# Four row scatters in flight: a rotation of four semaphores in a routed transformer block

## The chip, the cores and the metric

One core of a Trainium2 chip runs the whole program as one launch. The metric is device time in microseconds; of several runs the median is taken. The engines are TensorE (PE; its weight loads are listed as PEld), VectorE (DVE), ScalarE (ACT), GpSimd (POOL) and SyncE (SP, which only issues transfers and waits). DMA engines move data between HBM and the on-chip memory; an engine that issues a transfer goes on at once, and a semaphore tells of the landing.

## The reference

For x of shape (4, 1024, 256) it computes, per batch element, two modulated sublayers:

```python
h = layernorm(x) * (1 + ca) + sa
x = x + ga * attention(h)        # linear attention, rotary positions, 5-tap convolution of v, output gate
h = layernorm(x) * (1 + cb) + sb
x = x + gb * ffn(h)
```

The ffn routes each of the 4096 tokens to 6 of 32 experts:

```python
top_idx = top_k(softmax(h @ router.T) + bias, 6)
y_e = (silu(h @ gate_e) * (h @ up_e)) @ down_e         # width 128
out = sum over the token's 6 experts of weight_e * y_e + shared(h)
```

The shared expert, of width 256, is applied to every token.

## The kernel before

A front part treats the four batch elements (b = 0 to 3, 1024 tokens each, as 8 tiles of 128) in turn: normalisation, projections, attention, second normalisation, router, top 6. For each tile it makes the 128 rows that the experts will read: 256 values of h and 64 values of weights and places, 320 in all, 1280 bytes a row. They stand in one of two buffers, `hrows[b % 2]`, and the rows that they go to in `slots_i[b % 2]`.

POOL then scatters the rows into the HBM tensor `expert_rows`, sorted by expert. One scatter (`scatter_row`, the call at L563) sends the 128 rows of one tile to the places that they have for one of the 6 choices: 48 scatters for a batch element, 192 in all, of 160 KB each. All scatters of batch b add to the one semaphore `s_scat[b]`. POOL waits once for a batch's rows (`wait_rows`) and then issues its scatters one after another. Batches 0, 1 and 2 go out whole. Of batch 3 the first 16 go out at a few points where the shared expert has got so far, and the other 32 one after every third put of the expert stage.

Those who wait for a whole batch are:

- SP at L485, for batches 0 to 2, ahead of the first loads of expert rows (`load_blocks`, L478), and at L502, for batch 3, ahead of the second half's loads;
- ACT at L746, in `copy_rows`, and DVE at L1560, in `slots`, for the batch two before, whose buffer they write again.

SP also streams the weights of the 32 experts into on-chip memory (384 KB each, L443, L447, L452), in three pieces that wait for parts of the front to be done with that memory.

Meanwhile TensorE computes the shared expert on parts of the tokens (L905 gate and up, L934 down). Then comes the expert stage, 224 blocks of 128 rows, two blocks a step: SP loads them into a ring of 8, TensorE turns them (L1257), multiplies by gate and up (L1269) and by down (L1284), DVE weighs the result (L1808), and POOL puts the 128 result rows into `expert_outs` in token order (L594, a scatter of the same kind behind a wait for DVE). The first 112 blocks hold rows of batches 0 to 2 alone. Last, the planes of the 6 choices are read back, summed and stored.

Of the kernel before, what the change touches and what calls it, by code (L numbers as in the profile page):

```python
# [16 lines left out]
B, S, D = 4, 1024, 256  # L17
# [4 lines left out]
TILES = S // P  # L22
# [11 lines left out]
E, I, TOPK = 32, 128, 6  # L34
# [20 lines left out]
BY_PE = [[4, 5] if n in (0, 4) else [3, 4, 5] for n in range(8)]  # L55
BY_DVE = [[k for k in range(TOPK) if k not in by_pe] for by_pe in BY_PE]
EVERY = 3
LAPS = 2
UNROLL = LAPS * BUF
DUO = 2  # L60
# [22 lines left out]
FIRST_UNIT = FULL // UNROLL - len(UNITS)  # L83
UNIT_LOADS = FIRST_UNIT * LAPS


def adaln_block_kernel(nc, x, w_q, w_k, w_v, w_g, w_o, lepe_w, lepe_b, w_router, e_bias, w_experts,
                       w_sg, w_su, w_sd, c_t, w_mod, rope_dim, consts, rank_consts, out):
    ctx = ExitStack()
    with ctx:  # L90
# [6 lines left out]
        def sem(name):  # L97
            return ctx.enter_context(nc.semaphore(name))
# [184 lines left out]
        s_x_first, s_x_rest = [sem(f"s_x_first_in{hf}") for hf in range(HALVES)], sem("s_x_rest_in")  # L283
        s_w_gates, s_xhat_v = sem("s_gates_in"), sem("s_xhat_by_vector")
        s_stored = sem("s_padding_block_and_h2_stored")
        s_scat = [sem(f"s_rows_scattered{b}") for b in range(B)]
        s_pad = sem("s_padding_written")
        s_wall = sem("s_experts_in")
        s_shared_in = sem("s_shared_weights_in")
# [69 lines left out]
        def rounds(engine, body):  # L359
            body(0, True, False, True)  # L360
            for b in range(1, B - 1):
                body(b, True, True, True)
            body(B - 1, True, True, False)
            body(B, False, True, False)

        def out_banks(hf):

            return ps_kv[:] if hf else ps_wide[:, 0]

        def row_bank(p):  # L370

            return ps_narrow[:, 1 if p in (0, 3) else 0]
# [7 lines left out]
        def unit_at(p):  # L380

            n = p // DUOS_OF - FIRST_UNIT
            return n if 0 <= n < len(UNITS) else None
# [6 lines left out]
        def _(sp):  # L390
# [77 lines left out]
            def load_blocks(g, first_round):  # L468
                at_rows = nc.values_load_multi_w_load_instructions(
                    table[0:1, 1, g * BUF:(g + 1) * BUF], engines=(SP,), min_val=0, max_val=E * REGION,  # L470
                    skip_runtime_bounds_check_because="rows are kept within the padding block when the table is made")[1]
                for u in range(BUF):
                    j = g * BUF + u
                    at_row = at_rows[u]
                    if not first_round and u % DUO == 0:

                        sp.wait_ge(s_meta, (j - BUF) // DUO + 1)
                    sp.dma_start(xb[:, u, :], rows[bass.ds(at_row, P), :]).then_inc(s_xb[u], 16)  # L478
# [3 lines left out]
            first_padded = HALFWAY - -(-E // PADS)  # L482
            sp.wait_ge(s_table, 1)
            for b in range(B - 1):
                sp.wait_ge(s_scat[b], 16 * TILES * TOPK)  # L485
            load_blocks(0, True)
            for g in range(1, HALFWAY):
                load_blocks(g, False)
# [10 lines left out]

            sp.wait_ge(s_table, 3)  # L500
            sp.wait_ge(s_pad, 16 * E)
            sp.wait_ge(s_scat[B - 1], 16 * TILES * TOPK)  # L502
            load_blocks(HALFWAY, False)
            written = []

            def load_ahead(u):

                sp.dma_start(xb_end[:, u, :], rows[bass.ds(first_row_of(BLOCKS - BUF + u), P), :]).then_inc(s_xb_end[u], 16)
                for n in range(2 * u, 2 * u + 2):
                    written.append(sp.value_load(put_at[0:1, 1, n:n + 1], min_val=16 * HALFWAY // LAPS, max_val=16 * ROUNDS // LAPS))  # L510

# [41 lines left out]
            for u in range(UNROLL):  # L553
                sp.wait_ge(s_put[u], 16 * ROUNDS // LAPS)

        @block.gpsimd
        def _(pool):
            last_row = nc.gpsimd.to_reg(E * REGION - 1)
            last_out = nc.gpsimd.to_reg(OUT_ROWS - 1)

            def scatter_row(b, n):
                t, k = n // TOPK, n % TOPK
                nc.gpsimd.indirect_dma_start(rows, bass.IndirectOffsetOnAxis(ap=slots_i[b % 2][:, t, k:k + 1], axis=0),  # L563
                                             hrows[b % 2][:, t, :], None, bounds_check=last_row,
                                             oob_is_err=True).then_inc(s_scat[b], 16)

            def scatter_rows(b, first, end):
                for n in range(first, end):
                    scatter_row(b, n)

            def wait_rows(b):
                pool.wait_ge(s_slot, b + 2)
                pool.wait_ge(s_hrow, 1 + (b + 1) * PAIRS)

            for b in range(B - 1):
                wait_rows(b)
                scatter_rows(b, 0, TILES * TOPK)
            wait_rows(B - 1)
            scatter_rows(B - 1, 0, 3)
            pool.wait_ge(s_sd, BEFORE - 1)  # L580
            scatter_rows(B - 1, 3, 6)
            pool.wait_ge(s_su, BEFORE)
            scatter_rows(B - 1, 6, 9)
            pool.wait_ge(s_sd, BEFORE)
            scatter_rows(B - 1, 9, 11)
            pool.wait_ge(s_gu, 1)
            scatter_rows(B - 1, 11, 14)
            pool.wait_ge(s_gu, 2)
            scatter_rows(B - 1, 14, AHEAD)

            for j in range(BLOCKS):
                u = j % UNROLL
                pool.wait_ge(s_yc, j + 1)
                nc.gpsimd.indirect_dma_start(outs, bass.IndirectOffsetOnAxis(ap=meta_i[:, j % METAS, 1:2], axis=0),  # L594
                                             yb[j % OUTS], None, bounds_check=last_out,
                                             oob_is_err=False).then_inc(s_put[u], 16)
                n = AHEAD + j // EVERY
                if j % EVERY == EVERY - 1 and n < TILES * TOPK:
                    scatter_row(B - 1, n)

        @block.scalar
        def _(act):
# [77 lines left out]
            def body(b, front, back, follows):  # L680
# [32 lines left out]
                a = b - 1  # L713
# [29 lines left out]
                def copy_rows(p):  # L743

                    if p == 0 and a >= 2:
                        act.wait_ge(s_scat[a - 2], 16 * TILES * TOPK)  # L746
                    act.wait_ge(s_rowt, a * PAIRS + p + 1)
                    nc.scalar.copy(hrows[a % 2][:, 2 * p:2 * p + 2, 0:D],
                                   row_bank(p).rearrange("p (t d) -> p t d", d=D)).then_inc(s_hrow, 1)
# [34 lines left out]
                if back:  # L784
                    exponentials()
                    copy_rows(0)
                    copy_rows(1)
                if follows:
                    first_norm(b + 1)
                if back:  # L790
                    copy_rows(2)
# [8 lines left out]
                if follows:  # L800
# [5 lines left out]
                    copy_h1(b + 1, 3)  # L806

            rounds(act, body)

            for i in range(2, BEFORE):  # L810
# [61 lines left out]
        def _(pe):  # L872
# [101 lines left out]
            def body(b, front, back, follows):  # L974
# [211 lines left out]
                if front:  # L1186
# [51 lines left out]
                    if tabled:  # L1238
                        pe.wait_ge(s_hrow, 1 + a * PAIRS + PAIRS)
                        count(0, ps_narrow[:, 1])  # L1240

            rounds(pe, body)


# [140 lines left out]
        def _(dve):  # L1385
# [3 lines left out]
            def link(ins):  # L1389

                ins.then_inc(s_link, 1)
                linked[0] += 1
                dve.wait_ge(s_link, linked[0])
# [83 lines left out]
            def body(b, front, back, follows):  # L1477
                a = b - 1
# [77 lines left out]
                def slots():  # L1556


                    if a >= 2:
                        dve.wait_ge(s_scat[a - 2], 16 * TILES * TOPK)  # L1560
                    slot_i = slots_i[a % 2]
                    link(v.tensor_reduce(seen_here[:], mask.rearrange("p t e -> p e t"), AX_X, ALU.add))
                    v.tensor_tensor(seen[:], seen[:], seen_here[:], ALU.add)
                    for t in range(TILES):
                        last = v.max(slot8[:, t, :], comb[:, t, :])
                    link(last)
                    v.tensor_scalar(slot_i[:, :, 0:TOPK], slot8[:, :, 0:TOPK], -1.0, None, ALU.add)

                    link(v.tensor_tensor(comb, prob, mask, ALU.mult))
                    link(v.tensor_reduce(psm, comb, AX_X, ALU.add))  # L1570
# [133 lines left out]
                else:  # L1704
# [9 lines left out]
                    take_ranks()  # L1714
                    shared_mid(2)
                    slots()
                    rows_of_slots()
                if front:
                    close_o(0)
                    close_o(1)  # L1720
                    if hurry:
                        slots()
                    add_o(0)
                    if hurry:
                        rows_of_slots()
                    if tabled:
                        count_blocks(0, ps_narrow[:, 1])
                    add_o(1)
                    if tabled:
                        compare_blocks(0, ps_narrow[:, 1])  # L1730
# [37 lines left out]
            def make_table(late_half, ps):  # L1768
# [8 lines left out]
                v.tensor_scalar(table[:, 1, to], tab_f[:, 2, :], float(E * REGION), None, ALU.min).then_inc(s_table, 1)  # L1777

            rounds(dve, body)

            def middle(p):
# [53 lines left out]
            for p in range(DUOS):  # L1835
# [7 lines left out]
                at, n = p % DUOS_OF, unit_at(p)  # L1843
# [114 lines left out]
```

## Time and profile before

| | |
|---|---|
| time, median of 3 runs | 754.67 us (754.16 to 755.56) |
| the profiled execution: its time | 754.35 us |
| its span, first to last instruction | 752.5 us |
| mean granted TensorE clock | 0.995 |
| busy: PE, DVE, ACT, POOL | 714.4, 475.0, 392.7, 410.7 us |
| scatters of L563 | 192, 1004 ns each in the mean |
| puts of L594 | 224, 972 ns each in the mean |

Times in the profile are microseconds from the first instruction. A busy share is an average over stages; what a change is worth is read from the stage in which it acts and from what waits there. The landing of a transfer is counted from the start of the instruction that issued it, and the profile has it only for some of the scatters.

### The profile page before, as it was taken

How to read it: one execution, taken by the hardware profiler on the slowest of the kernel's cores; microseconds unless marked ns; L12 is line 12 of the kernel's file. 1: busy time of each engine (PE TensorE's matmuls, PEld its weight loads, DVE VectorE, ACT ScalarE, POOL GpSimd, SP SyncE). 2: the span in 40 equal slices, each digit the busy share in tenths (PEclk: the TensorE clock that was granted, in tenths of full speed). 3: DMA queues.
4: the chain of work that ended last, by engine and by line, in shares of the span. 5: the costliest groups of instructions: out<-in, count | busy, mean ns of one | idle time of the engine just before them, and what ended most of it. 6: DMA issues, size and time to landing. Idle time of an engine off the chain costs nothing.

```text
span 752.5 us, 13386 instructions
## 1 busy us (share of the span) xinstructions
PE 714.4 (95%) x4366; PEld 585.6 (78%) x4366; DVE 475.0 (63%) x1212; ACT 392.7 (52%) x930; POOL 410.7 (55%) x420
## 2 busy tenths in 40 slices
PE   4998999999998999989999999999999999999993
PEld 4666678577677566579999999998999999998451
DVE  3887889799899627335555444444444444446998
ACT  6476755865571553036665665554656565653000
POOL 0000000677777777777777777777666566666100
PEclk9999999999999999999999999999999999999997
DMA  8510010243343999366777778657765666579995
GB/s 325 175 66 0 1 57 1 96 182 120 128 181 122 383 411 363 131 234 221 252 253 252 260 254 284 221 180 230 223 205 172 194 213 197 188 247 390 400 411 188
DMA packets 82748, 158.30 MB, mean 210 GB/s; under 512 B 14446, under 2 KB 55667, under 8 KB 82424
## 3 DMA queue, kind: packets, MB, share of 16 engines
q1 hardware_dynamic: 58472, 96.60, 38.5%
q0 software_dynamic: 19968, 56.67, 20.2%
q10 hardware_dynamic: 4240, 4.19, 1.6%
q8 instruction: 35, 0.57, 0.3%
q14 instruction: 33, 0.27, 0.1%
HBM read 88.02 MB, written 73.57 MB: 215 GB/s over the span
## 4 chain that ended last, share of the span: by engine, by line
PE 60%; POOL 20%; DVE 9%; issue 7%; DMA 2%; ACT 1%; SPq 0%; DVEq 0%; POOLq 0%
POOL expert_rows L563 19%; PE ps_wide L1269 17%; PE ps_wide L1284 12%; PE ps_kv L1269 9%; PE ps_narrow L1257 6%; PE ps_wide L1029 3%; PE ps_wide L1022 2%; PE ps_kv L1365 1%; DVE arena L1859 1%; PE ps_narrow L1365 1%; DVE arena L1598 1%; PE ps_kv L1197 1%; PE ps_kv L1029 1%; PE ps_wide L905 1%; PE ps_narrow L981 1%
## 5 line engine op out<-in xcount | busy, mean ns | idle before, releaser
L563 POOL DMA_INDIRECT expert_rows<-arena,slot_i x192 | 192.7, 1004 | 192.0 <-DVE arena L1584 133.8
L594 POOL DMA_INDIRECT expert_outs<-arena,meta x224 | 217.7, 972 | 95.6 <-DVE arena L1808 52.4
L834 ACT COPY arena<-arena 128x512 f32 x224 | 127.4, 615 | 140.6 <-PE ps_narrow L1257 140.6
L1808 DVE TENSOR_SCALAR arena<-ps_wide,meta 128x256 f32<-128x256 f32 x224 | 98.1, 479 | 120.4 <-PE ps_wide L1284 119.3
L1269 PEld LDWEIGHTS ps_wide<-arena 128*128 128x128 f32 x1200 | 145.5, 192 | 3.9 <-issue 0.2
L1269 PE MATMUL ps_wide<-arena 128*128 128x128 f32 x1200 | 146.3, 275 | 0.0
L1284 PE MATMUL ps_wide<-arena 128*128 x448 | 115.3, 380 | 1.0 <-DVE arena L1784 0.5
L1284 PEld LDWEIGHTS ps_wide<-arena 128*128 128x128 f32 x448 | 76.5, 190 | 7.4 <-issue 1.6
L1269 PEld LDWEIGHTS ps_kv<-arena 128*128 128x128 f32 x592 | 71.8, 192 | 1.9
L1269 PE MATMUL ps_kv<-arena 128*128 128x128 f32 x592 | 72.2, 275 | 0.0
L817 ACT COPY arena<-ps_narrow 128x512 f32<-128x512 f32 x112 | 64.6, 577 | 10.3 <-PE ps_narrow L1257 10.3
L1257 PE MATMUL ps_narrow<-cst,arena 128*128 128x128 f32 x448 | 67.7, 273 | 1.8 <-DMA arena<-expert_rows 1.8
L1257 PEld LDWEIGHTS ps_narrow<-cst,arena 128*128 128x128 f32 x448 | 52.7, 142 | 2.7 <-DMA arena<-expert_rows 1.7
L1784 DVE TENSOR_TENSOR arena<-arena,ps_wide 128x256 f32<-128x256 f32 x75 | 31.6, 421 | 35.8 <-ACT arena L825 35.8
L1029 PE MATMUL ps_wide<-arena 128*128 128x512 f32 x104 | 47.2, 596 | 0.5 <-ACT arena L697 0.5
L905 PE MATMUL ps_wide<-arena 128*128 128x512 f32 x96 | 42.9, 596 | 0.0
L1797 DVE TENSOR_SCALAR meta<-arena 128x2 uint32 x224 | 30.7, 197 | 15.0 <-issue 15.0
L1029 PEld LDWEIGHTS ps_wide<-arena 128*128 128x128 f32 x104 | 19.6, 193 | 20.4 <-issue 19.3
L654 ACT ACTIVATE arena<-x,arena 128x256 f32<-128x256 f32 x56 | 28.3, 590 | 12.2 <-DVE arena L1409 12.2
L905 PEld LDWEIGHTS ps_wide<-arena 128*128 128x128 f32 x96 | 17.9, 190 | 20.0 <-issue 19.8
L613 ACT ACTIVATE arena<-ps_wide 128x1024 f32<-128x1024 f32 x7 | 7.1, 1020 | 48.0 <-PE ps_wide L905 48.0
L825 ACT ACTIVATE arena<-ps_wide 128x256 f32<-128x256 f32 x75 | 28.9, 385 | 2.3 <-PE ps_wide L1284 2.3
(244 smaller groups left out, 1049.8 us busy)
## 6 DMA issues: line engine op xcount, KB each, us to landing
arena<-expert_rows SPq DMA_DIRECT2D x224, 160.0 KB, 2.7
arena<-expert_outs SPq DMA_DIRECT2D x48, 512.0 KB, 12.2
arena<-w_experts SPq DMA_DIRECT2D x32, 384.0 KB
expert_rows<-pad_row SPq DMA_DIRECT2D x33, 160.0 KB, 4.7
expert_outs<-arena,meta POOLq DMA_INDIRECT x224, 3.2
out<-x ACTq DMA_DIRECT2D x7, 512.0 KB, 11.1
x<-x SPq DMA_DIRECT2D x3, 1024.0 KB, 10.9
h_cols<-arena SPq DMA_DIRECT2D x6, 512.0 KB, 3.6
```

Source lines behind the costliest of these rows:

```text
L563: nc.gpsimd.indirect_dma_start(rows, bass.IndirectOffsetOnAxis(ap=slots_i[b % 2][:, t, k:k + 1], axis=0), hrows[b % 2][:, t, :], None, bou ...
L594: nc.gpsimd.indirect_dma_start(outs, bass.IndirectOffsetOnAxis(ap=meta_i[:, j % METAS, 1:2], axis=0), yb[j % OUTS], None, bounds_check=las ...
L817: nc.scalar.copy(xbt[:, p % 2, :], ps_narrow[:, p % 2]).then_inc(s_xbc, 1)
L834: last = nc.scalar.copy(wgu[:, j % 4:j % 4 + 1, :], wall[:, bass.ds(expert[j], 1), 0:DOWN])
L905: last = mm(ps_wide[:, slot, m], w[:, c, m * P:(m + 1) * P], shared_cols[i][c], start=(c == 0), stop=(c == C - 1))
L1029: last = mm(banks[:, m], w[:, c, m * P:(m + 1) * P], rhs[:, c, hf * HALF:(hf + 1) * HALF], start=(c == 0), stop=(c == C - 1))
L1257: last = nc.tensor.transpose(ps_narrow[:, p % 2, (i * C + c) * P:(i * C + c + 1) * P], rows_in[:, u, c * P:(c + 1) * P], ident)
L1269: last = mm(bank[:, (half * DUO + i) * P:(half * DUO + i + 1) * P], wgu[:, (p * DUO + i) % 4, first:first + I], xbt[:, p % 2, (i * C + c) ...
L1284: last = mm(ps_wide[:, 1, p % 2, i * D:(i + 1) * D], hid[:, p % 2, i * P:(i + 1) * P], wall[:, bass.ds(expert[j], 1), DOWN:DOWN + D], star ...
L1784: v.tensor_tensor(hid[:, p % 2, :], hid[:, p % 2, :], gate_up_bank(p)[:, DUO * P:2 * DUO * P], ALU.mult).then_inc(s_hm, 1)
L1797: last = v.tensor_scalar(meta_i[:, j % METAS, :], rows_in[:, j % BUF, bass.ds(expert[j] * 2 + D, 2)].bitcast(U32), 0, None, ALU.bitwise_or)
L1808: v.tensor_scalar(yb[j % OUTS], ps_wide[:, 1, p % 2, j % DUO * D:(j % DUO + 1) * D], meta[:, j % METAS, 0:1], None, ALU.mult).then_inc(s_y ...
```

## The change

Four semaphores take the place of the four that counted a batch each. The scatters are numbered through all batches (`nth`), number `nth` adds to semaphore `nth % 4`, and from the fifth on each one first waits until the fourth before it has landed. Who waited for a whole batch now waits for all four semaphores, each at 12 landings a batch.

```diff
+FLIGHT = 4
+LANDINGS = TILES * TOPK // FLIGHT
...
-        s_scat = [sem(f"s_rows_scattered{b}") for b in range(B)]
+        s_scat = [sem(f"s_rows_scattered{i}") for i in range(FLIGHT)]
...
+        def wait_scattered(engine, b):
+
+            for i in range(FLIGHT):
+                engine.wait_ge(s_scat[i], 16 * LANDINGS * (b + 1))
...
             for b in range(B - 1):
-                sp.wait_ge(s_scat[b], 16 * TILES * TOPK)
+                wait_scattered(sp, b)
             load_blocks(0, True)
...
-            sp.wait_ge(s_scat[B - 1], 16 * TILES * TOPK)
+            wait_scattered(sp, B - 1)
             load_blocks(HALFWAY, False)
...
             def scatter_row(b, n):
                 t, k = n // TOPK, n % TOPK
+                nth = b * TILES * TOPK + n
+                if nth >= FLIGHT:
+                    pool.wait_ge(s_scat[nth % FLIGHT], 16 * (nth // FLIGHT))
                 nc.gpsimd.indirect_dma_start(rows, bass.IndirectOffsetOnAxis(ap=slots_i[b % 2][:, t, k:k + 1], axis=0),
                                              hrows[b % 2][:, t, :], None, bounds_check=last_row,
-                                             oob_is_err=True).then_inc(s_scat[b], 16)
+                                             oob_is_err=True).then_inc(s_scat[nth % FLIGHT], 16)
...
                     if p == 0 and a >= 2:
-                        act.wait_ge(s_scat[a - 2], 16 * TILES * TOPK)
+                        wait_scattered(act, a - 2)
...
                     if a >= 2:
-                        dve.wait_ge(s_scat[a - 2], 16 * TILES * TOPK)
+                        wait_scattered(dve, a - 2)
```

## Rows read from the trace of the kernel before

**Rows 1.** Page: chain by line; group L1808, busy us, mean ns, idle before.

```profile
POOL expert_rows L563 19%; PE ps_wide L1269 17%; PE ps_wide L1284 12%; PE ps_kv L1269 9%; PE ps_narrow L1257 6%; PE ps_wide L1029 3%; PE ps_wide L1022 2%; PE ps_kv L1365 1%; DVE arena L1859 1%; PE ps_narrow L1365 1%; DVE arena L1598 1%; PE ps_kv L1197 1%; PE ps_kv L1029 1%; PE ps_wide L905 1%; PE ps_narrow L981 1%
...
L1808 DVE TENSOR_SCALAR arena<-ps_wide,meta 128x256 f32<-128x256 f32 x224 | 98.1, 479 | 120.4 <-PE ps_wide L1284 119.3
```

**Rows 2.** Timeline of POOL: start us, us, line, operation, count, idle before and releaser.

```profile
134.22 1.13 POOL L563 DMA_INDIRECT expert_rows<-arena,slot_i  x1 [133.77 <-DVE arena L1584]
...
322.57 0.97 POOL L563 DMA_INDIRECT expert_rows<-arena,slot_i  x1 [0.30 <-issue]
```

**Rows 3.** Waits of POOL: us in total, times, longest us.

```profile
POOL expert_rows L563 <- issue: 58.2, 191, 0.3
...
POOL expert_outs L594 <- issue: 43.2, 140, 0.8
```

**Rows 4.** Chain in order of time, 318 to 345 us: start us, us, what.

```profile
325.07 0.03 SPq L485
325.10 0.04 issue
...
332.16 0.78 PE ps_narrow L1257 x4
```

**Rows 5.** Timeline of PE, 322 to 333 us.

```profile
327.25 3.72 PE L934 MATMUL ps_kv<-arena 128*128 128x256 f32 x16 [1.39 <-DVE arena L1467]
330.81 0.60 PE L1257 MATMUL ps_narrow<-cst,arena 128*128 128x128 f32 x4
332.16 0.78 PE L1257 MATMUL ps_narrow<-cst,arena 128*128 128x128 f32 x4 [0.75 <-DMA arena<-expert_rows]
```

**Rows 6.** Timeline of PE, 508 to 516 us.

```profile
512.47 0.44 PE L1257 MATMUL ps_narrow<-cst,arena 128*128 128x128 f32 x2 [0.74 <-DMA arena<-expert_rows]
513.24 0.44 PE L1257 MATMUL ps_narrow<-cst,arena 128*128 128x128 f32 x2 [0.33 <-DMA arena<-expert_rows]
```

**Rows 7.** Timeline of all engines, 538 to 542 us.

```profile
540.02 0.88 DVE L1808 TENSOR_SCALAR arena<-ps_wide,meta 128x256 f32<-128x256 f32 x2 [1.35 <-PE ps_wide L1284]
...
540.78 0.97 POOL L594 DMA_INDIRECT expert_outs<-arena,meta  x1 [0.84 <-DVE arena L1808]
```

**Rows 8.** Scatters of L563 from 134 to 243 us: landing after issue.

```profile
DMA to landing us min/median/max: 2.5/2.5/4.5
```

**Rows 9.** Scatters of L563 from 248 to 262 us: durations ns, starts, landing after issue.

```profile
L563 POOL DMA_INDIRECT expert_rows<-arena,slot_i x11: 969/973/974, 248.1 to 260.9; - x11
...
DMA to landing us min/median/max: 5.6/5.8/6.5
```

**Rows 10.** Windows: us, busy us of PE, PEld, DVE, ACT, POOL, clock, DMA share, GB/s.

```profile
245.00:255.00 10.00, 8.48 (x37) 6.45 (x36) 9.19 (x26) 1.82 (x10) 7.56 (x9) 1.00 1.00 369
...
290.00:300.00 10.00, 10.00 (x37) 5.97 (x37) 6.83 (x22) 1.02 (x1) 7.56 (x9) 1.00 1.00 360
300.00:323.00 23.00, 23.00 (x75) 13.96 (x74) 8.99 (x10) 3.11 (x4) 17.51 (x19) 1.00 0.37 134
```

**Rows 11.** Timelines of ACT at 283 us and of DVE at 298 us.

```profile
283.09 1.05 ACT L748 COPY arena<-ps_narrow 128x512 f32<-128x512 f32 x2
...
297.79 0.19 DVE L1567 TENSOR_SCALAR slot_i<-arena 128x48 uint32<-128x48 f32 x1
```

**Rows 12.** Windows at the end, columns as in rows 10.

```profile
741.00:744.60 3.60, 0.00 (x0) 0.00 (x0) 3.55 (x3) 0.00 (x0) 0.00 (x0) 1.00 0.40 137
744.70:752.50 7.80, 0.00 (x0) 0.00 (x0) 5.08 (x6) 0.00 (x0) 0.00 (x0) 0.50 0.20 69
```

**Rows 13.** Chain in order of time, at the start.

```profile
12.89 1.97 PE ps_narrow L981 x8
15.22 1.98 PE ps_narrow L981 x8
```

**Rows 14.** Timeline of all engines, 340 to 345 us.

```profile
340.52 0.88 DVE L1808 TENSOR_SCALAR arena<-ps_wide,meta 128x256 f32<-128x256 f32 x2 [0.37 <-PE ps_wide L1284]
...
344.28 0.97 POOL L594 DMA_INDIRECT expert_outs<-arena,meta  x1 [0.30 <-DVE arena L1808]
```

## The prediction

> **What bounds the kernel now.** I read the chain of work that ended last first, because it says which engine a delay would have to hit. By line [rows 1], the largest entry is not a TensorE line: 19% of the span is POOL at L563, the row scatters. The timeline of POOL shows why [rows 2]: from 134.22 us the scatters of batches 0, 1 and 2 stand one behind the other, 144 of them, the last issued at 322.57. The waits of POOL [rows 3] confirm that nothing holds them: 191 of the 192 scatters have only the engine's own issue time in front of them, 58.2 us in total or 0.30 each. With 0.97 for the instruction, a scatter costs 1.28 us, four cost 5.11. So the pace is that of issue, and landings are not looked at before the last of a batch.
>
> The chain in order of time [rows 4] shows what hangs on the 144th. SP waits at L485 until its landing at 325.07, reads the table (L469), loads rows, and TensorE turns the second pair of blocks at 332.16. TensorE's own timeline [rows 5] says how much room there is: its shared-expert work (L934) ends at about 330.8, the first turn follows at once, and the second waits 0.75 us for a load. Scatters and TensorE arrive together, so a later 144th scatter is a later expert stage, almost one for one. Behind it POOL goes on without a pause (48 more scatters, puts of L594 between them), and at L502 SP waits for the 192nd, where TensorE waits again, 0.74 and 0.33 us [rows 6].
>
> **The change, part by part.** *The satisfied wait.* Every scatter but the first four gets a wait. What a wait that is already met costs on POOL can be read off the puts, which have one each: their 140 gaps are 43.2 us, 0.31 each, against 0.30 for the scatters without [rows 3]. I take nothing. The other bound is a wait as an instruction of its own, as SP's L485 is: 0.03 plus 0.04 of issue [rows 4], 0.07 on 140 scatters or 9.8 us. The put is the same kind of instruction on the same engine, so it decides.
>
> *Where the wait is met late.* After a wait that did end late, POOL starts a fixed time behind the releaser: the first half of the L1808 pair of 540.02 ends at about 540.50 (0.48 for one, 0.88 for two that overlap), and the put starts at 540.78 [rows 1, 7], so 0.28 later. A scatter may then start when the fourth before it has landed, plus 0.28. Against the undisturbed 5.11 this bites when a landing takes over 4.83 us.
>
> Up to 243 us no landing does: 2.5 at the median, 4.5 at most [rows 8]. Here the change does nothing. While the expert weights stream in it bites: of the 11 scatters issued from 248 to 261 the landings are 5.6, 5.8 and 6.5 us (least, median, most) [rows 9]. The profile tells no landings behind that, so I carry 5.8 for as long as the cause lasts. The cause is seen in the DMA share: 1.00 in 245 to 255 and still 1.00 in 290 to 300 (1.00 to 1.03 in all six stretches), then 0.37 [rows 10]. That is 56 us, counted from 244.
>
> In this stretch four scatters take 5.8 + 0.28 = 6.08 us and not 5.11. Of 44 scatters 56 x (1 - 5.11 / 6.08) = 8.9 us of progress is lost, about seven scatters. They have to be issued afterwards, at 1.28 us each, so the 144th lands 8.9 us later.
>
> Bounds of this term: if the landing comes down to 4.83 with fewer in flight, nothing is lost. If it goes up to the 6.5 of rows 9, 56 x (1 - 5.11 / 6.78) = 13.8. I take 8.9 because the landings stay between 5.6 and 6.5 while the issue goes on at a constant rate. A backlog of the scatters' own would grow.
>
> The Trainium skill, "DMA: Bandwidth & Descriptors", section "Anatomy of one DMA", gives a GpSimd transfer about 2.0 us plus its bytes over 436 GB/s. For the 160 KB of a scatter that is an estimate of 2.4 us; by it no wait would bite and the time would stay at 754.7. Rows 8 agree with it (2.5), rows 9 do not (5.8), and the measurement decides. The Trainium skill, section "Queues, rings and completion order" of "DMA: Bandwidth & Descriptors", says that a semaphore's increment lands only after every earlier write of that DMA engine, whatever queue it came from. By that the weights hold the landing up and not the scatters' own number, which gives 764.7 and not 754.7; no run here shows the mechanism itself.
>
> *What else waits.* Three queues wait for a batch with four waits where one stood. The last scatter of each batch uses the fourth semaphore, waited for last, so nothing is left to do behind it. ACT (L746) and DVE (L1560) wait for batch 1 before they reuse its buffers. Its last scatter is issued at 260.9 [rows 9], lands 5.8 later and by the share of the stretch then past some 3 us after that, near 270; ACT copies at 283.09 and DVE writes the slots at 297.79 [rows 11]. Covered by over 12 us. In batch 3's interleaved part the fourth scatter back is twelve puts older, so its wait is always met.
>
> *The clock.* TensorE will now stand idle for about 9 us at 331, where it waited 0.75. After its last matmul, which ends at about 741, the granted clock stays 1.00 until 744.6 and is then 0.50 [rows 12], 2.4 to 1.2 GHz. The new gap is longer than that stretch, so I expect the fall in it. What it costs is bounded by nothing and by the start of the kernel: the first full-size turns come at 12.89 and are still slow at 15.22 and until 17.2, eight in 1.98 us [rows 13], where four take 0.60 at full clock [rows 5]. That is 4.3 us at half speed, 2.2 lost. I take that row. At 512 TensorE waits 1.07 us for loads in all [rows 6], which swallows as much, and 1.1 stays. POOL does not feel it: its first put starts at 344.28, 3.3 us after the L1808 that it needs (340.52 plus 0.48) [rows 14].
>
> **Sum.** The profiled execution took 754.35 us: 754.35 + 8.9 + 1.1 = 764.35. It lies 0.3 below the median of the runs, so 764.7.
>
> **The rivals.**
> *The landing shrinks.* In the weights' stretch 5.8 / 1.28 = 4.5 scatters are in flight. If their own number makes the landing long, four in flight bring it down, and from 4.83 us on no wait bites: 754.7, not slower. For it speaks that the fall needed is only 17%. Against it speak the level landings of rows 9 and that at the same rate it is 2.5 when the engines are free [rows 8].
> *Landings as at the start, everywhere.* If the long landings belong to one disturbed moment, the price of rows 8 holds: 754.7. This is where the Trainium skill's estimate of 2.4 us would lead. The six stretches at full DMA share speak against it.
> *The landing grows.* If the weights take what the scatters leave, it could be 6.5 or more for all: 13.8 + 1.1, 769.6; with no cover at 512, 770.7.
> *The wait is an instruction of its own.* 9.8 us more on the same chain: 774.5. The puts speak against it.
>
> **How the numbers follow.** The forecast has 0.74, the shrinking landing 0.10, the short landing everywhere 0.03, the growing one 0.09, the separate instruction 0.04. A measurement of this kernel can tell about 0.2%, 1.5 us, from no change. Slower holds 0.74 + 0.09 + 0.04 = 0.87. Of the shrinking landing I give 0.03 to faster, since something that keeps the queue shorter could help the loads beside it, and 0.07 to same, which with the 0.03 makes 0.10. The low end is a landing of 5.15 and no price for the clock (56 x (1 - 5.11 / 5.43) = 3.3): 758.0. The high end is 6.5 with the clock's whole price, 770.7, so the growing landing lies inside. The likeliest case alone, landings of 5.3 to 6.3, has 759.4 to 769.4.
>
> **What would show it.** Up to 243 us the scatters should stand as before, 1.28 us apart. From 244 to 300 every fourth gap of POOL before L563 should be near 1.3 us and not 0.30 and be put down to a landing; sum about 9 us. The 144th scatter should come near 331.5, SP's L485 end near 334, TensorE show an idle gap of about 9 us before L1257, and the granted clock a fall there and a return after the restart. From then on all should be shifted alike, with less waiting at the 192nd. I am wrong if the landings in the stretch are under 4.83 us, if the gap of met waits is over 0.30, or if TensorE's gap is much shorter than POOL's loss.

## The result, and the profile after

The changed kernel takes 764.76 us (median of 6 runs, 763.89 to 765.6) against 755.21 before, timed beside it (6 runs, 754.16 to 755.81): 1.0127 times as long, 95% interval 1.0114 to 1.014. The profiled execution took 764.5 us (span 762.7, mean granted clock 0.987). A second series gave 1.0131 [1.0114, 1.0147]; its profile (764.37) is called the second profile below. The forecast was 764.7, slower.

In the changed kernel the scatter is L573 (its wait L572, the batch wait of the others L371), the put L604, the table read L476, `load_blocks` L485, the turn L1267, gate and up L1279, down L1294, shared down L944. The page, from the chain by line and from its groups (busy us, mean ns, idle before):

```profile
PE ps_wide L1279 18%; POOL expert_rows L573 15%; PE ps_wide L1294 13%; PE ps_kv L1279 9%; DMA expert_rows<-arena,slot_i 7%; PE ps_narrow L1267 6%; PE ps_wide L1039 3%; PE ps_wide L1032 2%; PE ps_kv L1375 1%; DVE arena L1869 1%; PE ps_narrow L1375 1%; DVE arena L1608 1%; PE ps_kv L1207 1%; PE ps_kv L1303 1%; PE ps_wide L915 1%
...
L573 POOL DMA_INDIRECT expert_rows<-arena,slot_i x192 | 192.7, 1003 | 202.2 <-DVE arena L1594 134.4
```

The scatter itself is not slower (1003 ns against 1004). Against [rows 1], landings of scatters now stand in the chain. The waits of POOL after the change (us in total, times, longest) show how much:

```profile
POOL expert_rows L573 <- issue: 50.9, 167, 0.3
...
POOL expert_rows L573 <- DMA expert_rows<-arena,slot_i: 16.8, 24, 2.0
```

Of [rows 3], 24 scatters now stand behind a landing. The 16.8 us is not the loss: 24 gaps of 0.30 would be there without any wait, which leaves 9.6. Some of the 24 are gaps of 0.30 that a landing merely coincided with.

Where they lie is seen in the timeline of POOL after the change (start us, us, idle before and releaser):

```profile
244.49 1.24 POOL L573 DMA_INDIRECT expert_rows<-arena,slot_i  x1 [0.30 <-issue]
...
251.69 0.97 POOL L573 DMA_INDIRECT expert_rows<-arena,slot_i  x1 [1.98 <-DMA expert_rows<-arena,slot_i]
...
257.90 0.97 POOL L573 DMA_INDIRECT expert_rows<-arena,slot_i  x1 [1.28 <-DMA expert_rows<-arena,slot_i]
260.08 0.97 POOL L573 DMA_INDIRECT expert_rows<-arena,slot_i  x1 [1.22 <-DMA expert_rows<-arena,slot_i]
...
344.10 0.97 POOL L573 DMA_INDIRECT expert_rows<-arena,slot_i  x1 [0.54 <-DMA expert_rows<-arena,slot_i]
```

The scatter of 251.69 waits for the fourth before it, that of 244.49, which lands 6.9 us after its issue, near 251.4; 0.3 later POOL starts. Landings, from the changed kernel's scatters in three stretches (134 to 243, 248 to 284, 291 to 323 us):

```profile
L573 POOL DMA_INDIRECT expert_rows<-arena,slot_i x81: 969/973/2022, 134.8 to 241.9; - x81
...
DMA to landing us min/median/max: 2.5/2.5/3.8
...
L573 POOL DMA_INDIRECT expert_rows<-arena,slot_i x24: 967/972/1123, 247.3 to 284.0; - x24
...
  DMA expert_rows<-arena,slot_i: 11.7, 15
...
DMA to landing us min/median/max: 4.4/5.7/6.7
...
L573 POOL DMA_INDIRECT expert_rows<-arena,slot_i x24: 969/973/1137, 290.9 to 322.2; - x24
...
  DMA expert_rows<-arena,slot_i: 2.2, 2
```

Up to 243 us nothing changes. In the weights' stretch the landing is about as long as before (5.7 at the median; [rows 9]: 5.8), and 15 waits lose 11.7 - 15 x 0.30 = 7.2 us there; of the rest, 1.6 lies from 291 on, where SP loads the last five weights.

What the DMA engines do in 250 to 284 us tells why this is a pure loss. First the window of the kernel before, then those of the changed one (columns as in [rows 10]):

```profile
250.00:284.00 34.00, 30.42 (x128) 17.83 (x126) 14.11 (x41) 21.12 (x58) 25.77 (x28) 1.00 1.03 412
```

```profile
250.00:284.00 34.00, 31.03 (x131) 18.36 (x129) 14.08 (x41) 20.65 (x57) 20.42 (x22) 1.00 1.03 408
286.00:290.00 4.00, 4.00 (x16) 3.39 (x15) 2.52 (x27) 3.11 (x4) 3.08 (x4) 0.71 0.48 175
...
285.00:288.30 3.30, 3.30 (x12) 2.93 (x11) 3.08 (x29) 2.38 (x3) 1.94 (x2) 0.50 0.70 270
333.00:336.00 3.00, 0.12 (x1) 0.00 (x0) 2.45 (x2) 0.00 (x0) 2.28 (x3) 1.00 0.31 113
336.20:346.30 10.10, 6.49 (x27) 5.39 (x28) 0.62 (x4) 2.21 (x4) 7.69 (x8) 0.50 0.92 308
```

The engines are full both times and move the same, 412 and 408 GB/s, but POOL is busy 20.42 and not 25.77 us: 5.5 scatters of 0.97 us fewer. Their place goes to the weights, which nobody needs before the expert stage: SP's queue moves 10.24 MB in this window and not 9.48, POOL's 3.60 and not 4.50. So the weights run out sooner, and at 286 to 290 the engines are half idle (0.48; 1.00 before), while POOL, which issues one scatter in 1.28 us at best, can't fetch the lost ones back.

The chain in order of time, 328 to 346 us, after the change:

```profile
328.54 2.48 DMA expert_rows<-arena,slot_i
...
331.09 0.97 POOL expert_rows L573
...
332.37 2.49 DMA expert_rows<-arena,slot_i
...
334.87 0.03 SPq L371
...
341.78 0.69 PE ps_narrow L1267 x2
```

Its first rows need care: the landing of the scatter of 328.54 is that of the second before 331.09, not of the fourth, and the gap there is the bare 0.30. The chain took the landing that happened to come last, so the 7% of the chain by line is too much. From 332.37 on it is as in [rows 4]: landing, SP, table, loads, turn. TensorE there:

```profile
329.40 3.72 PE L944 MATMUL ps_kv<-arena 128*128 128x256 f32 x16 [1.38 <-DVE arena L1477]
338.46 1.31 PE L1267 MATMUL ps_narrow<-cst,arena 128*128 128x128 f32 x4 [5.34 <-DMA arena<-expert_rows]
340.03 0.66 PE L1267 MATMUL ps_narrow<-cst,arena 128*128 128x128 f32 x2 [0.27 <-DMA arena<-expert_rows]
341.78 0.69 PE L1267 MATMUL ps_narrow<-cst,arena 128*128 128x128 f32 x2 [1.09 <-DMA arena<-expert_rows]
342.26 3.62 PE L1279 MATMUL ps_wide<-arena 128*128 128x128 f32 x16
```

Against [rows 5] it waits 5.34 + 0.27 + 1.09 = 6.7 us. The granted clock is still 1.00 while it idles at 333 to 336, 0.50 (1.2 GHz, not 2.4) from 336.2 to 346.3, and 1.00 again behind that (windows above). It had also been 0.50 at 285 to 288.3; in the second profile it had not.

How the delay runs through, in us of each profiled execution. The start of a scatter or put is its row in the timeline of POOL; the loss is the sum of what POOL's gaps ahead of scatters have over 0.305:

| | before | after | second profile |
|---|---|---|---|
| 1st scatter | 134.22 | 134.82 | 134.28 |
| loss, 83rd to 144th scatter | 0.01 | 9.29 | 9.48 |
| 144th scatter | 322.57 | 332.37 | 331.97 |
| loss, batch 3's 48 scatters | 0.04 | 0.29 | 0.60 |
| first put | 344.28 | 354.35 | 354.25 |
| 192nd scatter | 506.74 | 516.96 | 516.78 |
| time less the 192nd's start | 247.61 | 247.54 | 247.59 |

The last row is the plainest finding: in all three executions the end stands 247.6 us behind the 192nd scatter. (In the kernels further down that also have 16 scatters ahead of the puts it is 247.6 to 249.4.) The time rose by 10.15 us, and POOL's row from the first scatter to the 192nd got longer by 9.6 us and began 0.6 later; in the second profile it got longer by 10.0 and began 0.06 later.

### The profile page after: what moved, and what is told of

Its sections match the earlier page's. It is cut to its first block, busy times and chain, and to the rows that moved or that the text cites. A ratio compares the mean times of both kernels' runs of the same rounds, so it can differ in the third digit from the quotient of the medians.

```text
span 762.7 us, 13403 instructions
## 1 busy us (share of the span) xinstructions
PE 719.6 (94%) x4366; PEld 589.4 (77%) x4366; DVE 475.9 (62%) x1212; ACT 392.9 (52%) x930; POOL 410.8 (54%) x420
## 4 chain that ended last, share of the span: by engine, by line
PE 61%; POOL 15%; DVE 9%; DMA 8%; issue 6%; ACT 1%; SPq 0%; DVEq 0%; POOLq 0%
PE ps_wide L1279 18%; POOL expert_rows L573 15%; PE ps_wide L1294 13%; PE ps_kv L1279 9%; DMA expert_rows<-arena,slot_i 7%; PE ps_narrow L1267 6%; PE ps_wide L1039 3%; PE ps_wide L1032 2%; PE ps_kv L1375 1%; DVE arena L1869 1%; PE ps_narrow L1375 1%; DVE arena L1608 1%; PE ps_kv L1207 1%; PE ps_kv L1303 1%; PE ps_wide L915 1%
## 5 line engine op out<-in xcount | busy, mean ns | idle before, releaser
L573 POOL DMA_INDIRECT expert_rows<-arena,slot_i x192 | 192.7, 1003 | 202.2 <-DVE arena L1594 134.4
L604 POOL DMA_INDIRECT expert_outs<-arena,meta x224 | 217.9, 973 | 95.5 <-DVE arena L1818 51.5
L1279 PEld LDWEIGHTS ps_wide<-arena 128*128 128x128 f32 x1200 | 147.2, 194 | 3.9 <-issue 0.2
L1279 PE MATMUL ps_wide<-arena 128*128 128x128 f32 x1200 | 147.9, 277 | 0.0
L1294 PE MATMUL ps_wide<-arena 128*128 x448 | 115.3, 380 | 1.1 <-issue 0.5
L1294 PEld LDWEIGHTS ps_wide<-arena 128*128 128x128 f32 x448 | 76.5, 190 | 7.5 <-issue 1.7
L1267 PE MATMUL ps_narrow<-cst,arena 128*128 128x128 f32 x448 | 69.2, 277 | 6.7 <-DMA arena<-expert_rows 6.7
L1279 PEld LDWEIGHTS ps_kv<-arena 128*128 128x128 f32 x592 | 71.7, 192 | 1.9
L1279 PE MATMUL ps_kv<-arena 128*128 128x128 f32 x592 | 72.2, 275 | 0.0
L1267 PEld LDWEIGHTS ps_narrow<-cst,arena 128*128 128x128 f32 x448 | 53.4, 144 | 8.4 <-DMA arena<-expert_rows 7.8
```

Of the source, the lines that this page charges most:

```text
L1267: last = nc.tensor.transpose(ps_narrow[:, p % 2, (i * C + c) * P:(i * C + c + 1) * P], rows_in[:, u, c * P:(c + 1) * P], ident)
L1279: last = mm(bank[:, (half * DUO + i) * P:(half * DUO + i + 1) * P], wgu[:, (p * DUO + i) % 4, first:first + I], xbt[:, p % 2, (i * C + c) ...
L1294: last = mm(ps_wide[:, 1, p % 2, i * D:(i + 1) * D], hid[:, p % 2, i * P:(i + 1) * P], wall[:, bass.ds(expert[j], 1), DOWN:DOWN + D], star ...
```

## The experiments

The theory: in the weights' stretch the landing has a length that other transfers set, about 5.8 us, and four in flight then pay. Its rivals: the scatters' own number in flight makes the landing; the waits or the four semaphores cost by themselves; the clock and TensorE's late start make a part of the time. All edits are to the changed kernel unless said otherwise; each ratio is to the kernel before, timed on the same chip.

**Six in flight.**

```diff
-FLIGHT = 4
+FLIGHT = 6
```

> Six in flight: waits and rotation as in the change, but a wait bites only over 7.38 us, which no landing reached. Theory A and B: 754.7, within 0.2% of the kernel before, POOL 1.28 us a scatter throughout, no clock fall at 331. Rival (the waits as such cost, or the rotation does): about as slow as with four, 764.

754.76 us, ratio 0.9997 [0.9988, 1.0007]. All the waits and the rotation are there, and they cost nothing. POOL's waits in this kernel:

```profile
POOL expert_rows L573 <- issue: 57.3, 188, 0.3
...
POOL expert_rows L573 <- DMA expert_rows<-arena,slot_i: 0.9, 3, 0.3
```

The landings, 11 scatters from 248.2 to 261.0, are 5.7, 5.8 and 6.4 us (least, median, most). Six take 7.67 us to issue, so no landing under 7.39 is felt.

**Five in flight.**

```diff
-FLIGHT = 4
+FLIGHT = 5
...
-                engine.wait_ge(s_scat[i], 16 * LANDINGS * (b + 1))
+                engine.wait_ge(s_scat[i], 16 * len(range(i, TILES * TOPK * (b + 1), FLIGHT)))
```

> Five in flight. Five scatters take 6.39 us, so a wait bites only where a landing takes over 6.11 us. Theory A: only the first few landings of each burst of weights (6.3 to 7.0 us) do, about 1.4 us in all, 755 to 757; the landings of the stretch stay at 5.4 to 6.0. Theory B: landings near those of the kernel before, no loss, 754.7. A cost of the wait itself would show as about 1.28 us a scatter growing at met waits.

758.49 us (756.86 to 759.51), ratio 1.005 [1.0034, 1.0067]: above what was expected. Its profiled execution is the fastest of the four, with a loss of 2.77 us from the 83rd to the 144th scatter. From 243 to 299 us:

```profile
L572 POOL DMA_INDIRECT expert_rows<-arena,slot_i x42: 967/973/1237, 243.4 to 299.0; - x42
...
  DMA expert_rows<-arena,slot_i: 2.6, 4
...
DMA to landing us min/median/max: 3.3/5.8/7.2
```

The median landing is below the 6.11 that five in flight allow, the longest is above. Near its threshold this limit pays by the tail of the landings, not by their median; 1.4 us had been expected for that tail. (The four rows make only 2.6 - 4 x 0.30 = 1.4 of the 2.77, since the profile puts other late gaps, one of 1.34 us ahead of 285.73, down to issue.)

**Three in flight.**

```diff
-FLIGHT = 4
+FLIGHT = 3
```

> Three in flight in place of four. Undisturbed, three scatters take 3.83 us, so a wait bites where a landing takes over 3.83 - 0.28 = 3.55 us. Theory A (the weights' stream alone makes the landing long, however many scatters are in flight): landings in the stretch stay at 5.4 to 5.8, the 56 us stretch loses 56 x (1 - 3.83 / 6.08) = 20.7, the places with landings of 3.8 to 4.5 ahead of 243 us about 2 more, the clock about 1: 778.5, 776 to 781. Theory B (the scatters' own number makes it long, landing in proportion): three in flight bring it to about 4.3, 56 x (1 - 3.83 / 4.58) = 9.2, about 765 to 767, not much slower than with four.

781.64 us, ratio 1.035 [1.0333, 1.0367], just above the range expected. This is what tells the main rival apart. From 252 to 280 us:

```profile
L573 POOL DMA_INDIRECT expert_rows<-arena,slot_i x14: 967/972/1326, 252.6 to 279.8; - x14
...
  DMA expert_rows<-arena,slot_i: 16.8, 10
...
DMA to landing us min/median/max: 5.6/5.6/7.4
```

With three in flight the landing is 5.6 us, with four 5.7, with five and six 5.8: it hardly depends on their own number. Three per 5.6 + 0.28 is one per 1.96 us, and 13 steps from 252.6 to 279.8 are 2.09. The loss is 20.11 us from the 83rd to the 144th, 3.25 before that (about 2 had been expected there) and, not in what was expected, 2.31 in batch 3's scatters behind the 144th.

**Two weight transfers at a time.** SP issues the 384 KB transfers of the expert weights with two semaphores in rotation, so that at most two are outstanding (the three loops at L450, L454 and L459, and the waits for the weights on ACT and PE, follow suit):

```diff
+            def load_expert(e):
+
+                if e >= WEIGHTS:
+                    sp.wait_ge(s_wall[e % WEIGHTS], 16 * (e // WEIGHTS))
+                sp.dma_start(wall[:, e], w_experts[:, e]).then_inc(s_wall[e % WEIGHTS], 16)
```

> Four in flight as in the change, but the expert weights are also limited: at most two of their 384 KB transfers outstanding (two semaphores in rotation on SP's queue). Theory A1 (the landing is long because of the weight transfers queued up ahead in the DMA engines): at most 2 x 384 KB at the 411 GB/s of the stretch, 1.9 us, stand ahead, landings come to 4.4 or less, under 4.83, no wait bites, POOL keeps 1.28 us a scatter, 754.7 to 757. Theory A2 (a fully busy DMA share alone makes the landing long, whatever is queued): landings stay over 5, about 762 to 765.

765.09 us, ratio 1.0136 [1.0109, 1.0164]. The time decides nothing here. The last load of the shared expert's tokens stood behind the slower weights on SP's queue, and TensorE waited 9.96 us for it at 316 to 326, so that the gain on POOL could not be seen. The landings had become shorter, 4.6 us at the median from 252 to 284. So it was run again with that load (`load_h2(5)`, L432) moved ahead of the last five weights:

> Weights limited to two transfers outstanding as in the run before, and the load of h2's part 5 (which the run before left behind the weights on SP's queue, so that TensorE waited 10 us for it) issued ahead of the last five experts. Theory A1: landings about 4.4 again; TensorE's wait of 10 us is gone; the expert stage starts when the 144th scatter has landed, near 332.5 us, and the time is 759 to 763, below the change. If the wait for part 5 was covered by the scatters: 764 to 765 as before.

760.58 us, ratio 1.0071 [1.0054, 1.0088]. Its window of 250 to 284 us and its scatters (L580) from 252 to 284:

```profile
250.00:284.00 34.00, 30.49 (x128) 17.90 (x126) 14.12 (x41) 21.21 (x58) 24.56 (x26) 1.00 0.93 305
```

```profile
L580 POOL DMA_INDIRECT expert_rows<-arena,slot_i x26: 967/973/976, 251.1 to 283.7; - x26
...
DMA to landing us min/median/max: 3.6/4.7/5.1
```

Same scatters, same four in flight, less queued beside them: the landing falls from 5.7 to 4.7 us, and POOL is busy 24.56 us of the 34 and not 20.42. Two gaps at 251 and 253 us, behind loads of 512 KB, lose 1.8 us; from there to 284 only 0.6 is lost, where the changed kernel loses 5.4. But the weights now take until about 320, and 3.9 us more are lost behind 284, in one gap of 1.71 ahead of 287.82 and in gaps of 0.9 to 1.2 at 313 to 323, just behind part 5's load, where a landing takes 6.2 us. So 6.19 us are lost in all.

**No weights beside the scatters.** The three loops for the expert weights are moved behind SP's wait for batches 0 to 2, ahead of the first loads of rows.

> The change, with all expert weights issued only when the scatters of batches 0 to 2 have landed, ahead of the first loads of expert rows. Theory A (the weights' stream makes the landings long): without it landings stay at 2.5, 4.5 at most, POOL issues 1.28 us apart up to the 144th, which comes at 322.6 to 324 us as in the kernel before; no gap put down to a landing. The time itself is worse, since 32 x 384 KB at 411 GB/s, 30.6 us, then stand ahead of the expert stage: about 782. Rival (something else in 244 to 300 us makes the landings long, or four in flight cost 9 us anywhere): the 144th at 331 to 333 us.

790.54 us (two runs), ratio 1.0469 [1.0448, 1.0489]. The time was missed: the expert stage waits for the weights, and TensorE stands 35.06 us before 366.11. The scatters are what was asked. From 244 to 300 us, and the window of 256 to 300:

```profile
L573 POOL DMA_INDIRECT expert_rows<-arena,slot_i x43: 970/975/1241, 243.8 to 299.9; - x43
...
  DMA expert_rows<-arena,slot_i: 2.3, 2
...
DMA to landing us min/median/max: 2.5/2.5/7.0
```

```profile
256.00:300.00 44.00, 41.48 (x179) 26.41 (x178) 21.83 (x83) 22.65 (x49) 33.40 (x35) 1.00 0.38 139
```

With four in flight and the weights gone the landing is 2.5 us and the 144th scatter stands at 324.44. The loss up to there is 1.71 us, all of it behind the scatter of 244 us, where SP issues three loads of 512 KB (L432) and a landing takes 7.0. Where the weights stream now, from 327 us on, the long landings are back: batch 3's scatters up to 345 us land after up to 6.2 us, and two of them wait 2.19 and 1.32 us. So of the 9.3 to 9.5 about 7.7 is the weights', and 1.7 that of these loads, which the forecast had not seen.

**TensorE kept busy.** Matmuls on the shared weights, whose result nothing reads, are put around the first turn, 24 before and 8 behind; then 12 and 4.

```diff
+            keep_busy(24)
             turn_blocks(0)
+            keep_busy(8)
```

> The change, with 32 matmuls of 128x256 more on TensorE, whose results nobody reads: 24 ahead of the first turn of a block and 8 behind it, 5.2 and 1.7 us of work in the idle gap. First theory (the idle gap lets the clock fall, which costs 2.2 us of the first steps, of which the waits at the second half's loads give back about 1.1): clock 1.00 through 330 to 350 us, the first 16 matmuls of gate and up 1.95 us and not 3.62, a wait of about 1 us for loads is back near 523 us, 763.6, that is 0.1 to 0.2% under the change. Rival (the clock's fall costs nothing in the end, the scatters alone set the end): the same time as the change. If all 2.2 stay: 762.6.

> The change with 16 matmuls of 128x256 more on TensorE whose results nobody reads (12 ahead of the first turn, 4 behind it), half of the run before, whose 64 passes ran on past the landing of the first loads. Granted clock 1.00 through 330 to 350 us, first 16 matmuls of gate and up in 1.95 us at about 342. New theory (POOL's 192nd scatter sets the end and TensorE's clock is covered by the wait for the second half's loads): the time stays that of the change, 764.4 to 765, the 192nd scatter plus 247.6 us, and a wait for loads near 523 us is longer. First theory (1.1 us of the clock's price is in the end): 763.6.

The first, 765.32 us, ratio 1.0136 [1.012, 1.0153], failed as a measurement. A matmul of 128x256 counts as two in the trace, the filling was twice as long as reckoned, and the first L1279 came at 346.36, over 4 us later than without. At full clock TensorE then made up a part of this, but its first turn of the second half comes at 525.14 with no wait ahead of it, 2.1 us later than in the changed kernel (523.01). So here TensorE itself sets the end, and the run says nothing of what the clock costs. The second, 765.62, ratio 1.0141 [1.0126, 1.0156], did what it was made for. PE and two windows of this kernel:

```profile
341.95 1.95 PE L1279 MATMUL ps_wide<-arena 128*128 128x128 f32 x16
...
523.22 1.16 PE L1267 MATMUL ps_narrow<-cst,arena 128*128 128x128 f32 x4 [2.33 <-DMA arena<-expert_rows]
```

```profile
330.00:350.00 20.00, 19.20 (x124) 17.27 (x123) 4.52 (x13) 6.54 (x13) 15.00 (x16) 1.00 0.71 240
524.00:527.20 3.20, 2.96 (x10) 2.23 (x9) 0.47 (x2) 1.91 (x4) 2.59 (x3) 0.50 0.93 286
```

The clock stays at 2.4 GHz and L1279 takes 1.95 us and not 3.62, but the time is no lower. TensorE is early at the second half's loads and waits 2.33 us there for the 192nd scatter (517.30), so what the clock gave back goes into that wait: what the fall at 336 costs is covered. The clock falls in the new wait, and the end stands 248.7 us behind the 192nd scatter and not 247.6. That this fall makes the run 0.9 us longer than the change is likely, but was not tested by itself.

**One scatter more ahead.** Of batch 3, 17 and not 16 scatters go out before the puts (`AHEAD`). Then the 192nd comes three puts earlier. In the kernel before, in the changed one, and in the changed one with the 12 and 4 matmuls:

```diff
-AHEAD = 16
+AHEAD = 17
```

> The kernel before, with 17 in place of 16 of batch 3's scatters ahead of the first put, so that the 192nd scatter has 93 and not 96 puts in front of it and comes 3.8 us earlier, near 503 us. New theory (the landing of the 192nd sets when TensorE goes on at 512 us): TensorE's waits there, 0.74, 0.33 and 0.48 us, go away, 753.3 to 754.2, and from then on TensorE alone sets the end. Rival (TensorE was the bound anyway, or the puts that come later fill the 14 result buffers and hold TensorE up): 754.9 or more.

> The change, with 17 of batch 3's scatters ahead of the first put. New theory: the 192nd comes near 513 us and no longer sets the end; TensorE's own path (start of the expert stage set by the 144th scatter, 2.2 us of the clock's fall) does, 763.4 to 764.5. If the 192nd were all of it: 761.

> The change, with 17 of batch 3's scatters ahead of the first put and the 16 matmuls that keep the clock up. With the 192nd out of the way the clock's fall should show whole: about 2 us under the run with the 17 alone, 761.5 to 762.5. Rival (the fall costs nothing): the same as that run.

The kernel before gets to 752.92 us (11 runs), ratio 0.9974 [0.9965, 0.9982]: faster than both kernels, and a little below what was expected. Its 192nd scatter goes out at 503.19 and the waits of [rows 6] are gone:

```profile
512.12 0.60 PE L1257 MATMUL ps_narrow<-cst,arena 128*128 128x128 f32 x4
```

The changed kernel gets to 762.95, ratio 1.0109 [1.0094, 1.0123]. That is 10.0 us above the kernel before with the same edit, so the loss does not hang on TensorE's wait for the 192nd: without that wait, which neither kernel shows, it comes by the first turn. The turn behind the first gate and up starts at 335.13 us in the one and at 345.31 in the other, 10.2 later, of which 9.0 is the later start and 1.2 the slower clock. With the matmuls, 762.47, ratio 1.0106 [1.0093, 1.0119]; but the clock fell all the same, near 337.8, and 0.5, where about 2 had been expected, is within the spread of the runs. The 1.2 is thus read from one pair of profiles and not confirmed by an experiment.

Four sizes of the limit, one stretch:

| in flight | landing allowed, N x 1.278 - 0.28 | loss, 83rd to 144th | ratio |
|---|---|---|---|
| 3 | 3.55 | 20.11 | 1.035 |
| 4 | 4.83 | 9.29, 9.48 | 1.0127, 1.0131 |
| 5 | 6.11 | 2.77 | 1.005 |
| 6 | 7.39 | 0.01 | 0.9997 |

## Why the forecast of 764.7 came out at 764.76, and which of its steps did not hold

**Held: the chain.** The scatters' pace sets when the expert stage starts, and met waits cost nothing (six in flight). Nobody else who waits for a batch became late. The trace now puts one wait of ACT at its copies (229.85 us) down to a scatter's landing, 3.24 us; but it was 3.22 before, for TensorE's turn, so only the name is new.

**Held: the landing's length.** 5.8 us was carried from 11 scatters through the stretch; it was 5.7 in the changed kernel. The first two rivals, a landing that shrinks with the scatters' own number and a short landing everywhere, fall with three in flight (5.6 us). So does the growing one.

The Trainium skill, "DMA: Bandwidth & Descriptors", section "Anatomy of one DMA", leads to an estimate of 2.4 us for 160 KB. The runs show 2.5 with the weights moved away (DMA share 0.38) and 5.6 to 5.8 beside them (1.03), so the estimate fits engines with room to spare and not full ones. The Trainium skill, section "Queues, rings and completion order" of "DMA: Bandwidth & Descriptors", says that the semaphore's increment comes after every earlier write of the DMA engine, whatever queue it came from. The runs agree with it (beside the weights the landing is longer, and with two of them outstanding it is 4.7), but none shows the order of the writes itself.

**Size a little off, cause too narrow.** The term of 8.9 us is 9.29 and 9.48. Its working took 56 us of even landings and put all on the weights. In fact the stretch has a hole at 286 to 290, because the limit itself lets the weights through faster, and it has landings of 6.9 at its start, from the loads of 512 KB. The two work against each other.

**Failed: every fourth gap.** The gaps are not even: in the first profile they come mostly in pairs, with 0.3 to 2.0 us and not 1.3, and in the second every fourth scatter waits at first (2.17, 2.88 and 1.14 us) and then every second one, for less. The sum is about as said.

**Failed: batch 3's scatters at nothing.** The prediction took them for safe because twelve puts lie between one and the fourth before it. For the first 16 that does not hold, as they go out ahead of the puts: some of them run beside the loads of expert rows at 336 to 346 us, and 0.29 and 0.60 us are lost there.

**Failed: the clock's 1.1 us, and the idle time.** The fall came where it was named, and the restart at half speed cost about what was said: one L1279 of 3.62 for 1.95 and the turns beside it, some 2.2 us. TensorE's gap was 6.7 us, 8.2 in the second profile, and not 9. (A gap much shorter than POOL's loss was named as a sign of being wrong, and 6.7 against 9.29 comes near it.) In the first L944 began 2.15 late, 0.6 of it the front's and the rest behind the slow clock at 285. But nothing of the 2.2 reaches the end. The step took the 1.07 us that TensorE waited at 512 as the whole of the cover. It is not, since the 192nd scatter comes later too, and TensorE still waits for it. In the second profile, after 2.2 us lost, the chain at 516 to 524 us is still landing, SP, loads, and then TensorE:

```profile
516.78 2.50 DMA expert_rows<-arena,slot_i
...
520.80 2.37 DMA arena<-expert_rows
...
523.21 0.44 PE ps_narrow L1267 x2
```

In the first profile the same turn has no wait ahead of it in TensorE's timeline:

```profile
523.01 0.82 PE L1267 MATMUL ps_narrow<-cst,arena 128*128 128x128 f32 x4
```

There TensorE and the loads arrive together: the turn takes 0.82 us and not 0.60, and 0.55 of idling follows. With 17 scatters ahead, where TensorE waits for nothing, the changed kernel's end stands 240.5 us behind this turn (762.78 - 522.31). By that estimate TensorE alone would have ended at 763.5, so the 192nd scatter sets the end of the first profile too, by about 1 us.

So the 10.0 to 10.15 us are 9.3 to 9.5 in the stretch, 0.3 to 0.6 in batch 3 and up to 0.6 from the front's start, where the forecast had 8.9 and 1.1. That the two sums agree to 0.1 us is in part luck: the clock's 1.1 us, which did not reach the end, stands where the stretch's missing 0.4 to 0.6, batch 3's loss and the later start should have stood.

**What stays open.** How the DMA engines hold up a landing (write order, or the queue of descriptors) no run here separates. Why five in flight lose more in most runs than in the profiled one is not seen in a profile.

## What to carry to other kernels

Price a limit on transfers in flight by the landing times in the busiest stretch of the DMA engines, tail included: N times the issue pace must exceed the longest landing plus the 0.28 us of release, or the long landings become time, as they did here with three, four and five. A long landing need not come from too many of your own transfers; look at what else is in the engines at that moment, and remember that holding back the urgent stream gives its bandwidth to the one that isn't. Before a secondary price such as the clock's is added, follow it to the next wait that both streams share, and ask whether that wait has moved as well.

## What the runs showed of the hardware

- The landing of a 160 KB row scatter is 2.5 us with the DMA engines at a share of 0.38 and 5.6 to 5.8 at 1.03, level, and nearly the same for 3, 4, 5 and 6 in flight. With two weight transfers of 384 KB outstanding (share 0.93) it is 4.7.
- Full engines move about 410 GB/s whoever feeds them (412 with 28 scatters in the window, 408 with 22).
- The granted clock fell at 285 us in one execution of the changed kernel and not in another of the same program, though TensorE's idle times just ahead were alike, 0.75 us the longest.
